# A message-passing layer: 208 instead of 192 groups ordered by source, the second-layer bias written by ScalarE, and a rearranged preparation

**Profile.** One profiled execution on the slowest core, in us unless ns is written; L12 is line 12 of the kernel. 1 busy time (PEld: TensorE's weight loads), 2 busy tenths in 40 slices (PEclk: granted clock), 3 DMA queues, 4 the chain that ended last, 5 costly groups with the idle time before them and its releaser, 6 DMA issues. The chain is left out here.

```text
span 5029.1 us, 118209 instructions
## 1 busy us (share of the span) xinstructions
PE 4521.4 (90%) x34838; PEld 3557.9 (71%) x34838; DVE 3896.8 (77%) x15641; ACT 2524.1 (50%) x5352; POOL 3922.1 (78%) x2414
## 2 busy tenths in 40 slices
PE   3499889999999999999999999999999999999955
PEld 3366667777777777777777777777777777778833
DVE  6366568888788888888888888888888778899934
ACT  3377655555555555555555555555555555521122
POOL 4288888888888888888888888888888888885572
PEclk8699999999999999999999999999999999999977
DMA  6577676666666666666666676666666666653376
GB/s 231 176 149 139 122 132 113 113 114 118 108 123 114 111 117 112 106 125 114 111 115 113 108 126 115 112 113 119 106 131 112 109 112 111 106 95 65 53 137 191
DMA packets 941197, 602.99 MB, mean 120 GB/s; under 512 B 698607, under 2 KB 823796, under 8 KB 938235
## 3 DMA queue, kind: packets, MB, share of 16 engines
q1 hardware_dynamic: 481688, 470.46, 32.3%
q0 software_dynamic: 340512, 81.19, 26.9%
q10 hardware_dynamic: 118374, 43.74, 3.5%
HBM read 430.12 MB, written 164.93 MB: 118 GB/s over the span
## 5 line engine op out<-in xcount | busy, mean ns | idle before, releaser
L1368 POOL DMA_INDIRECT flow<-flow_sb,slot_u x2360 | 3830.4, 1623 | 854.9 <-issue 653.7
L1194 PE MATMUL ps_s<-tile_sb,hot 128*128 128x193 bf16 x13790 | 1411.2, 249 | 172.7 <-DVE hot L1076 157.2
L1194 PEld LDWEIGHTS ps_s<-tile_sb,hot 128*128 128x128 bf16 x13790 | 1185.1, 100 | 324.3 <-DVE hot L1076 289.6
L1076 DVE TENSOR_SCALAR hot<-count,offset 128x512 bf16<-128x512 uint16 x4128 | 1312.5, 378 | 6.3 <-PE ps_s L1194 0.4
L1240 PE MATMUL ps_z<-w_second,hidden 128*128 128x128 f32 x6256 | 928.6, 293 | 0.0
L1240 PEld LDWEIGHTS ps_z<-w_second,hidden 128*128 128x128 f32 x6256 | 777.2, 195 | 181.3 <-issue 181.3
L1310 ACT ACTIVATE hidden<-ps_h 128x512 f32<-128x512 f32 x782 | 466.2, 596 | 777.6 <-PE ps_h L1253 777.1
L1250 PE MATMUL ps_h<-maskedT,w_edge 128*128 128x512 f32 x1564 | 828.8, 612 | 0.0
L1262 PEld LDWEIGHTS ps_f<-both,same 128*128 128x128 f32 x4720 | 625.5, 193 | 235.8 <-issue 190.9
L1285 ACT ACTIVATE maskedT<-ps_t 128x512 f32<-128x512 f32 x782 | 459.0, 587 | 523.7 <-PE ps_t L1227 501.5
L1122 DVE SCALAR_TENSOR_TENSOR same<-keys_sb,col,tri 128x128 f32<-128x128 uint16 x2360 | 687.9, 344 | 0.0
(11 more groups left out here) (133 smaller groups left out, 3639.3 us busy)
## 6 DMA issues: line engine op xcount, KB each, us to landing
keys_sb<-row_keys SPq DMA_DIRECT2D x590, 256.0 KB
edges_sb<-in_edge_attr SPq DMA_DIRECT2D x782, 128.0 KB
order_sb<-order_keys SPq DMA_DIRECT2D x192, 256.0 KB
flow<-flow_sb,slot_u POOLq DMA_INDIRECT x2360
stash<-in_order ACTq DMA_DIRECT2D x192, 196.0 KB
tile_sb<-stash SPq DMA_DIRECT2D x96, 392.0 KB, 3.9
window<-proj SPq DMA_DIRECT2D x782, 31.5 KB
keys_sb<-row_keys SPq DMA_DIRECT2D x192, 128.0 KB
```

What stands on the lines that cost most here:

```text
L1076: nc.vector.tensor_scalar(hot[:, u % HOT, 0:unit["width"]], keep["count"][:, 0:unit["width"]], offset[:, c % 2, at:at + 1], None, ALU.is_e ...
L1194: last = nc.tensor.matmul(ps_s[:, q % 3, side * SPAN:(side + 1) * SPAN], hot[:, u % HOT, b * P:(b + 1) * P], tile_sb[:, unit["lot"] % FIN, ...
L1368: pool.indirect_dma_start(out=tables[c], out_offset=bass.IndirectOffsetOnAxis(ap=slot_u[:, k % FLOWS, t:t + 1], axis=0), in_=flow_sb[:, k ...
```

**Starting point.**

| what | before |
|---|---|
| median of three runs | 5029.06 us (5028.99 to 5034.23) |
| the profiled execution | 5030.84 us, span 5029.1 us |
| TensorE busy | 4521.4 us (90%) |
| VectorE busy | 3896.8 us (77%) |
| GpSimd busy | 3922.1 us (78%) |
| ScalarE busy | 2524.1 us (50%) |
| scatters (DMA_INDIRECT, GpSimd) | 2360 |
| products of the units, one-hot tiles | 13790, 4128 |
| ACTIVATE both<-ps_z (ScalarE) | 782, 592 ns each |
| first load of the edge phase issued at | 233.52 us |

**Reference program.**

```python
def _mlp2(h, W1, b1, W2, b2):
    return relu(relu(h @ W1 + b1) @ W2 + b2)
h = relu(_layernorm(x))
row, col = src, dst
edge_in = concatenate([h[col], edge_attr], axis=1)                      # 400000 x 128
flow_out = segment_sum(_mlp2(edge_in, Wo1, bo1, Wo2, bo2) * (row < col), row)
flow_in = segment_sum(_mlp2(edge_in, Wi1, bi1, Wi2, bi2) * (row > col), row)
out = x + _mlp2(concatenate([flow_in, flow_out], axis=1), Wn1, bn1, Wn2, bn2)
```

**Modification.** Sorted groups become 208, in batches of 32 six times and one of 16. One in 3.63 groups is sorted after the first batch, one in 5 in the last. The last batch's units may reach place 778. The bias of the second layer is no longer a product of TensorE: ScalarE writes it into PSUM right after it has read the group before, from a tile that holds it in all partitions, and the products of the second layer add to it (the first group keeps the product). In the preparation GpSimd's subtraction of `dst` from `src` goes (VectorE compares instead), the normalisation is done in place and for all steps ahead, the column work begins one step later and its VectorE part stands ahead of the projection's rest, and the stores of the keys are issued between the steps.

```diff
-SPACING = (3, 4, 4, 4, 4, 4)
-PER_BATCH = 32
+SPACING = (3,) + 5 * (3.63,) + (5,)
+SIZES = 6 * (32,) + (16,)
-SORTED = BATCHES * PER_BATCH
-RANKS = P // PER_BATCH
-BINS = GROUP // RANKS
+SORTED = sum(SIZES)
+STARTS = [sum(SIZES[:b]) for b in range(BATCHES + 1)]
+RANKS = [P // size for size in SIZES]
+BINS = [GROUP // ranks for ranks in RANKS]
...
+LAST = 4
...
-            end = ends[(batch + 2) * PER_BATCH - 1] + 7 if batch + 1 < BATCHES else self.length - 16
+            end = ends[STARTS[batch + 2] - 1] + 7 if batch + 1 < BATCHES else self.length - LAST
...
-        COLS_FROM = 6
+        COLS_FROM = 7
...
-            with nc.allow_non_contiguous_dma(reason="one base a group, once"):
-                sp.wait_ge(base_made, 1)
-                sp.dma_start(bases.rearrange("b q -> q b"), base_i[:]).then_inc(bases_out, 16)
...
+                if s == COLS_FROM + 1:
+                    sp.wait_ge(order_made, SB)
+                    sp.dma_start(order_keys.rearrange("(b q) e -> q b e", q=P), order_r).then_inc(order_stored, 16)
...
+                if s == COLS_FROM + 3:
+                    sp.wait_ge(bases_out, 16)
+                    sp.dma_start(keep["base_row"][:], bases.rearrange("(a b) q -> a (b q)", a=1)).then_inc(bases_in, 16)
+                if s == steps - 2:
+                    sp.wait_ge(rows_made, 1)
+                    sp.dma_start(row_keys.rearrange("(b q) k -> q b k", q=P),
+                                 rows_u.rearrange("q b k e -> q b (k e)")).then_inc(rows_stored, 16)
...
-            pool.tensor_tensor(apart, src_i[:], dst_i[:], ALU.subtract).then_inc(subtracted, 1)
             pool.wait_ge(rstd_made, 1)
...
-                if s >= 2:
-                    pool.wait_ge(hT_tr, s - 1)
-                pool.tensor_tensor(normed[:, s % 2, :, :], x_sb[:, nodes_of(s), :],
+                pool.tensor_tensor(x_sb[:, nodes_of(s), :], x_sb[:, nodes_of(s), :],
...
-            for s in range(2):
+            for s in range(steps):
                 norm(s)
             for s in range(steps):
-                if s + 2 < steps:
-                    norm(s + 2)
                 third(s)
...
             for s in range(COLS_FROM, steps):
+                b = s - COLS_FROM
+                if b:
+                    slot_column(b - 1)
                 rest_of(s)
-                b = s - COLS_FROM
-                if b < NB:
-                    rows = rows_of(b)
...
-                if 1 <= b <= NB:
-                    slot_column(b - 1)
+                rows = rows_of(b)
...
                     pe.wait_ge(hidden_made, c + 1)
-                    if c >= 1:
-                        pe.wait_ge(both_made, c)
-                    nc.tensor.matmul(
-                        ps_z[:].rearrange("p (t n) -> p t n", t=TILES), keep["ones3"][:],
-                        keep["bias3"][:, B_SECOND:B_SECOND + 2 * FEAT].unsqueeze(1).to_broadcast([3, TILES, 2 * FEAT]),
-                        start=True, stop=False)
+                    if c:
+                        pe.wait_ge(seeded, c)
+                    else:
+                        nc.tensor.matmul(
+                            ps_z[:].rearrange("p (t n) -> p t n", t=TILES), keep["ones3"][:],
+                            keep["bias3"][:, B_SECOND:B_SECOND + 2 * FEAT].unsqueeze(1)
+                            .to_broadcast([3, TILES, 2 * FEAT]), start=True, stop=False)
...
                     act.activation(both[:, c % BOTHS, :, :, :].rearrange("p t d f -> p (t d f)"), ps_z[:],
                                    ACT.Relu).then_inc(both_made, 1)
+                    if plan.at(c + 1):
+                        act.wait_ge(both_made, c + 1)
+                        act.activation(ps_z[:].rearrange("p (t n) -> p t n", t=TILES),
+                                       keep["b_second"][:].unsqueeze(1).to_broadcast([P, TILES, 2 * FEAT]),
+                                       ACT.Copy).then_inc(seeded, 1)
```

More of the change, by code:

```diff
@@ L28 @@
 TABLES = 3
-SPACING = (3, 4, 4, 4, 4, 4)
-PER_BATCH = 32
+SPACING = (3,) + 5 * (3.63,) + (5,)
+SIZES = 6 * (32,) + (16,)
 BATCHES = len(SPACING)
-SORTED = BATCHES * PER_BATCH
-RANKS = P // PER_BATCH
-BINS = GROUP // RANKS
+SORTED = sum(SIZES)
+STARTS = [sum(SIZES[:b]) for b in range(BATCHES + 1)]
+RANKS = [P // size for size in SIZES]
+BINS = [GROUP // ranks for ranks in RANKS]
 LOT = 8
-LOTS = BINS // LOT
+LOTS = [bins // LOT for bins in BINS]
+FIRST_LOT = [sum(LOTS[:b]) for b in range(BATCHES + 1)]
 PARTS = 3
@@ L79, in __init__, with batch_of @@
         assert 2 * self.padded + GROUP < 1 << 15 and self.padded * GROUP < 1 << 23
+def batch_of(n):
+    return max(b for b in range(BATCHES) if STARTS[b] <= n)
 class Plan:
@@ L95, in __init__ @@
         ends = []
+        due = 1.0
         for n in range(SORTED):
-            self.order.append((False, next(scattered)))
+            while len(self.order) < int(due):
+                self.order.append((False, next(scattered)))
             ends.append(len(self.order))
             self.order.append((True, n))
-            self.order += [(False, next(scattered)) for _ in range(SPACING[n // PER_BATCH] - 2)]
+            due += SPACING[batch_of(n)]
         self.order += [(False, g) for g in scattered]
@@ L108, in __init__ @@
         self.n_scattered = self.scattered[-1]
-        self.low, self.high = self.ranges(sh)
+        self.ranges_of = {ranks: self.ranges(sh, ranks) for ranks in set(RANKS)}
         self.lay_out(sh, ends)
@@ L123, in ordinal, with ranges @@
         return n - self.scattered[n] if self.is_sorted[n] else self.scattered[n]
-    def ranges(self, sh):
+    def ranges(self, sh, ranks):
+        bins = GROUP // ranks
         logs = [0.0]
@@ L137, in ranges @@
         low = []
-        for b in range(BINS):
+        for b in range(bins):
             a, z = 0, sh.nodes - 1
@@ L141, in ranges @@
                 mid = (a + z) // 2
-                if 1.0 - at_most(mid, RANKS * b) > TAIL:
+                if 1.0 - at_most(mid, ranks * b) > TAIL:
                     z = mid
@@ L146, in ranges @@
             low.append(max(0, a - 2))
-        high = [sh.nodes - low[BINS - 1 - b] for b in range(BINS)]
+        high = [sh.nodes - low[bins - 1 - b] for b in range(bins)]
         return low, high
@@ L154, in lay_out @@
         for batch in range(BATCHES):
+            low, high = self.ranges_of[RANKS[batch]]
             sides = []
-            for e in (batch * PER_BATCH * GROUP, (batch + 1) * PER_BATCH * GROUP):
+            for e in (STARTS[batch] * GROUP, STARTS[batch + 1] * GROUP):
                 q = e / sh.edges
@@ L163, in lay_out @@
             starts += [(h, min(h + CHUNK, to_dst + 1), 1) for h in range(0, to_dst + 1, CHUNK)]
-            begin = ends[(batch + 1) * PER_BATCH - 1] + 7
-            end = ends[(batch + 2) * PER_BATCH - 1] + 7 if batch + 1 < BATCHES else self.length - 16
+            begin = ends[STARTS[batch + 1] - 1] + 7
+            end = ends[STARTS[batch + 2] - 1] + 7 if batch + 1 < BATCHES else self.length - LAST
             mine = []
             for h0, h1, kind in sorted(starts):
-                tiles = [b for b in range(BINS) if self.low[b] < h1 * P and self.high[b] > h0 * P]
+                tiles = [b for b in range(BINS[batch]) if low[b] < h1 * P and high[b] > h0 * P]
                 assert tiles == list(range(tiles[0], tiles[-1] + 1))
@@ L177, in lay_out @@
                 for lot in range(tiles[0] // LOT, tiles[-1] // LOT + 1):
-                    self.first_use.setdefault(batch * LOTS + lot, len(self.units) + len(mine))
+                    self.first_use.setdefault(FIRST_LOT[batch] + lot, len(self.units) + len(mine))
                 for b in tiles:
-                    blocks = [h for h in range(h0, h1) if self.low[b] < (h + 1) * P and self.high[b] > h * P]
-                    mine.append({"chunk": chunk, "tile": b, "lot": batch * LOTS + b // LOT, "width": (h1 - h0) * P,
+                    blocks = [h for h in range(h0, h1) if low[b] < (h + 1) * P and high[b] > h * P]
+                    mine.append({"chunk": chunk, "tile": b, "lot": FIRST_LOT[batch] + b // LOT, "width": (h1 - h0) * P,
                                  "blocks": [(h - h0, pairs[(h - h0) // 2], (h - h0) % 2) for h in blocks]})
@@ L208, in lay_out @@
         self.load_at = [[] for _ in range(self.length)]
-        for lot in range(BATCHES * LOTS):
+        for lot in range(FIRST_LOT[-1]):
+            batch = max(b for b in range(BATCHES) if FIRST_LOT[b] <= lot)
             first = self.units[self.first_use[lot]]["position"]
-            when = ends[(lot // LOTS + 1) * PER_BATCH - 1] + 8
+            when = ends[STARTS[batch + 1] - 1] + 8
             if lot >= FIN:
@@ L233, in gnn_kernel @@
     tables = [dram(f"flow{t}", (sh.slots + P, FEAT)) for t in range(TABLES)]
-    stash = [dram(f"stash{b}", (GROUP, PER_BATCH, ROW), BF16) for b in range(BATCHES)]
+    stash = [dram(f"stash{b}", (GROUP, SIZES[b], ROW), BF16) for b in range(BATCHES)]
```

(99 more changed lines are left out.)

**Outcome.** The edit saved 4.5% of the run time.

| | before | after |
|---|---|---|
| median | 5029.02 us (5028.49 to 5034.23, 4 runs) | 4804.68 us (4794.41 to 4813.94, 4 runs) |
| ratio, 95% interval | 1 | 0.9551 [0.953, 0.9572] |
| span of the profiled execution | 5029.1 us | 4800.5 us |
| TensorE, VectorE busy | 90%, 77% | 88%, 84% |
| ScalarE, GpSimd busy | 50%, 78% | 63%, 79% |

What follows compares the result with a forecast made beforehand. The prediction took GpSimd's scatters to bound the kernel between preparation and tail, TensorE close behind. Its terms summed as 5029 - 45 - 65 - 55 = 4864 us, range 4795 to 4935 us.

Steps and rivals of the forecast that it cites:

- What bounds the steady part: Between preparation and tail: GpSimd's scatter queue sets the pace, asking 5.62 us a group, with TensorE close behind at 5.41.
- TensorE's and VectorE's load: Steady part: TensorE goes from 5.56 to 5.41 us a group, VectorE from 4.8 to about 5.0 us.
- The steady term: Some 640 groups at 5.82 us become 581 at 5.68 us and 59 at about 6.4 us: about -45 us.
- The tail: Last batch's rush: about 350 units in 14 places, some 12 us each, fewer scatters, 10 us given back: about -65 us.
- The preparation: Before the edge phase: stores move forward, slower steps stop waiting for column work, GpSimd's subtraction goes: -55 us of 233.
- The strongest way to end slower: Steady part: ScalarE's bias write, some 0.6 us on every group's loop, if uncovered: about 6.2 us a group, about 5150 us.
- The three terms: Whole kernel: steady part -45 us, tail -65 us and preparation -55 us, taken from 5029 us.

**Why the prediction was right, and which term was too small.**

The main cause of the 224 us: GpSimd's queue of indirect scatters sets the pace of the edge phase up to its last rush, and the change gives it fewer scatters per group while taking off TensorE the time that this needs. The queue does 825 scatters in 1600 us before and after, 1.94 us each; 577 groups of the steady part took 3352 us and take 3254 us. Neither half does that alone. With the new preparation only, the kernel took 4971.75 us; with ScalarE's bias added, 4974.83 us; with the new plan added but the bias still a product, 4908.67 us; with both, 4804.68 us. So some 60 us of the 224 are the preparation's, and the rest is the pair's; 64 us of that rest go when the last batch of 16 sorted groups is left out (4868.8 us). No run lightened the queue without giving TensorE and VectorE more units; that fewer scatters are what shortens the steady part rests on the queue's 1.94 us a scatter, which did not change while their number in these 577 groups fell from 1732 to 1674.

- **What bounds the steady part.** The prediction said the queue, with TensorE close behind. Shown from both sides: relieving TensorE under the old plan of 192 sorted groups changed nothing, and the new plan with the product kept ran TensorE at 98% and left the steady places (a place is one group's turn in the order of the 782) at 5.80 us for 5.81.
- **TensorE's and VectorE's load.** Predicted 5.41 and 5.0 us a group; the trace has 3027.39 / 577 = 5.25 and 2872.97 / 577 = 4.98. TensorE fell by 0.16 us more than predicted: the prediction took off only the bias product's own 0.39 us. With the bias product the eight second-layer products behind it took 323.8 / 275 = 1.18 us a group, without it 307.5 / 284 = 1.08 us: that is 0.09 of the 0.16 us. Why they are slower behind it is open. The line of before, 1600 to 3200 us:

```profile
L1240 PE MATMUL ps_z<-w_second,hidden 128*128 128x128 f32 x2200 | 323.8, 291 | 0.0
```

- **The steady term, the one that was mis-sized.** The prediction took -45 us up to the last rush: 581 groups from 5.82 to 5.68 us, less what 59 groups lose by running at 6.4 instead of 5.82 us. Measured is -98 us for the 577 places, at 5.64 us, and +2 us from there to place 743, where the old rush began. Two slips: 581 x (5.82 - 5.68) = 81 us for the pace where 98 came, and 59 x (6.4 - 5.82) = 34 us for a loss that does not exist. The kernel before took 6.25 us a place there too (64 places in 400 us), so the 6.3 us of after cost nothing against it. In both kernels few of these groups are sorted, and the queue does its scatters at the same 1.9 us each. A rate read from the middle of the kernel was used for a stretch near its end.
- **The tail.** Predicted -65 us; from place 743 to the node phase it went from 480.6 to about 410 us, -71. The units of the last batch fell into 19 places of 10.9 us (759 to 777), not 14 of 12. The prediction's -65 us held 10 us of loss because the ends of units, sums and table lie closer together, and that loss is not seen. The node phase started 11.6 us after the last scatter instruction ended, 10.4 us before. While sums and nodes were moved the queue stood still for up to 5.5 us at a time, waiting for its scatters to land, but it did so in the kernel before as well, and for longer. GpSimd's waits from the end of the dense places to the node phase (what it waited for, us in total, times, longest), before and after:

```profile
POOL flow L1368 <- DMA flow<-flow_sb,slot_u: 20.2, 11, 8.2
```

```profile
POOL flow L1387 <- DMA flow<-flow_sb,slot_u: 14.6, 6, 5.5
```

- **The preparation.** Predicted -55 us, measured -64.3 us in the trace; alone it was worth 43 to 72 us. The parts were as said: stores moved forward (10.5 us), the normalisation begun earlier (12 us), steps of 14 us down to 6 or 7 us, but for one that still took 14.8 us.
- **The strongest way to end slower.** The prediction feared that ScalarE's write of the bias, between its read of one group's second layer and TensorE's next, would stand on the loop of every group and lead to about 5150 us. It takes 0.602 us, and leaving the bias out altogether gave a ratio of 0.9553 against 0.9551: hidden, as far as this can be measured.

The three terms missed by 51, 6 and 9 us, all to the same side; the node phase took back 2. From 4864 us that leads to 4800 us, the span of the profiled execution. So the mechanism was right and nothing cancelled, but the gain was under-rated by a quarter: the median, 4804.68 us, lies only 10 us inside the range of 4795 to 4935 us.

**What to carry to other kernels.**

When two engines are both near their limit, price a change as a pair. Here relieving the second engine alone paid nothing, and moving work onto it without relieving it left the steady pace where it was and paid mainly near the end (63 us in all). Taking the bias product, 0.39 us a group by its own row, off TensorE was worth 0 us under the old plan and 104 us under the new one, so a trial of that half alone would have thrown it away.

Read the rate of a stretch from that stretch: here 64 places near the end took 6.25 us each where the middle took 5.81. And where a batch is finished only after its last input has come, a small last batch can shorten the rush at the end; here it gave 64 us, half of the 124 us that its 64 saved scatters promised.

**What the hardware showed beyond that.**

A product with 3 rows costs TensorE as much as one with 126: in the trace with one product of the bias product's shape added to the first layer, 385 ns for that shape (3x512 bf16) and 389 ns for the window's (126x512 bf16). The Trainium skill (TensorE: Matmul & The Clock Gate, "Why this matters for your kernels") states that a single product over 32 rows takes the time of one over 128; the trace agrees with it at 3 rows.

One VectorE instruction of the preparation, with two inputs in SBUF, took 4.28 us; before, with 768 columns instead of 832 and no GpSimd instruction beside it, 0.96 us. It started during GpSimd's subtraction and ended about 0.9 us after it. It took 4.2 to 4.3 us in all six other new kernels too. It stands in the preparation's one slow step, of 14.8 us; the five instructions of VectorE that make these columns took 8.2 us there, of which this one's delay is 3.3 us. The timeline of after:

```profile
124.75 4.30 POOL L563 TENSOR_TENSOR proj_parts<-sums,proj_parts 128x1792 bf16<-128x1792 f32 x1 [2.52 <-ACT proj_parts L620]
...
125.67 4.28 DVE L727 SCALAR_TENSOR_TENSOR order_col<-sums,place 128x832 f32<-128x832 f32 x1
```

The Trainium skill (SBUF — State Buffer, "Who interferes with whom") says that a VectorE instruction with two SBUF inputs contends with a GpSimd instruction that reads SBUF, and that the later one is blocked until the other has ended; the trace agrees: 129.05 us, the end of GpSimd's, plus the 0.96 us that such an instruction takes is 130.0 us, and it ended at 129.95 us.
